# Router steps moved from in front of the residual to behind the division of attention, in the last pair steps

### What is the reference?

```python
x = x + jnp.tanh(g_xattn[0]) * _L0_xattn_ref(_layernorm(x), ctx_2048, Wq, Wg, bg, Wkv, Wo)
x = x + jnp.tanh(g_ffn[0]) * _L0_ffn_ref(_layernorm(x), gate_w, w1, w2, sw1, sw2)

# the attention: q, k through a feature map, no softmax over positions
kv_summary = jnp.einsum('bhsd,bhse->bhde', k, v)
z = 1.0 / (jnp.einsum('bhld,bhd->bhl', q, k_sum)[..., None] + EPS)
attn = jnp.einsum('bhld,bhde->bhle', q, kv_summary) * z
out = attn * gate @ Wo.T

# the router
scores = jax.nn.sigmoid(xf @ gate_w.T)
group_scores = jax.lax.top_k(sg, 2)[0].sum(axis=-1)
_, gidx = jax.lax.top_k(group_scores, 2)
masked = (sg * gmask[:, :, None]).reshape(N, E)
tw, ti = jax.lax.top_k(masked, 2)
tw = tw / (tw.sum(axis=-1, keepdims=True) + 1e-20)
```

### What was edited?

`step_of_pair` gets a third place for router work, `middle`, between `divide(i - 1)` and `key_features(i)`. Masking and first pick of chunk 0 go from the end of step 4 to the middle of step 5; the slots of chunk 0 from the end of step 5 to the middle of step 6; the group scores of chunk 1 from early to late in step 6; rewriting of the two columns of the second payload of chunk 0, and masking and first pick of chunk 1, to the middle of step 7. `place(1)` stays late in step 7. No instruction is added or removed.

```diff
-            def step_of_pair(i, early=None, late=None, counted=None):
+            def step_of_pair(i, middle=None, early=None, late=None):
...
                 elif not first:
                     divide(i - 1)
-                if counted is not None:
-                    read_places(counted)
+                if middle is not None:
+                    middle()
                 key_features(i, first)
...
-            step_of_pair(PAIRS - 4, lambda: group_scores(0), lambda: mask_and_pick(0))
-            step_of_pair(PAIRS - 3, lambda: pick_second(0), lambda: place(0))
-            step_of_pair(PAIRS - 2, lambda: group_scores(1), lambda: mask_and_pick(1))
-            second_payload(0)
-            step_of_pair(PAIRS - 1, lambda: pick_second(1), lambda: place(1))
+            def send_second_and_pick(sent, picked):
+                second_payload(sent)
+                mask_and_pick(picked)
+
+            step_of_pair(PAIRS - 4, early=lambda: group_scores(0))
+            step_of_pair(PAIRS - 3, lambda: mask_and_pick(0), lambda: pick_second(0), lambda: read_places(0))
+            step_of_pair(PAIRS - 2, lambda: slots(0), lambda: group_scores(1))
+            step_of_pair(PAIRS - 1, lambda: send_second_and_pick(0, 1), lambda: pick_second(1), lambda: place(1))
```

### What does the profiler show before the change?

How to read it: one execution, slowest core, us unless ns; L and a number is a source line. 1 busy time by engine, 2 the same in 40 slices (tenths; PEclk the granted TensorE clock), 3 DMA queues, 4 the chain that set the end, 5 groups by cost and what they waited for, 6 DMA issues and landing times.

```text
span 243.7 us, 4893 instructions
## 1 busy us (share of the span) xinstructions
PE 219.1 (90%) x1336; PEld 184.7 (76%) x1337; DVE 147.0 (60%) x436; ACT 109.1 (45%) x243; POOL 128.7 (53%) x169
## 2 busy tenths in 40 slices
PE   0787999999989999699999989999999999999950
PEld 0364889898968897685767768999999998989930
DVE  1755465454876859576886964444444566657760
ACT  0363648484828383625775443333333333333300
POOL 0965072626242683747577783644555456556560
PEclk9999999999999999999999999999999999999985
DMA  6793505050514075012032698856564777596331
GB/s 205 254 330 95 154 11 163 0 164 2 160 35 129 1 222 170 22 65 78 33 110 100 188 265 213 234 164 174 175 187 138 209 228 211 171 301 192 104 114 43
DMA packets 33567, 35.44 MB, mean 145 GB/s; under 512 B 4566, under 2 KB 31112, under 8 KB 33547
## 3 DMA queue, kind: packets, MB, share of 16 engines
q1 hardware_dynamic: 26912, 24.58, 35.6%
q0 software_dynamic: 3792, 8.43, 9.6%
q10 hardware_dynamic: 2843, 2.19, 2.9%
HBM read 22.41 MB, written 14.73 MB: 152 GB/s over the span
## 4 chain that ended last, share of the span: by engine, by line
PE 59%; DVE 15%; POOL 7%; DMA 6%; issue 6%; ACT 3%; SPq 2%; POOLq 1%; DVEq 0%; ACTq 0%
PE ps_nd L1451 11%; PE ps_o L1469 8%; PE ps_g L1469 8%; PE ps_kv L1460 4%; PE ps_o L1269 4%; PE ps_kv L1206 4%; POOL sent_rows L572 3%; DMA wkv_sb<-in_wkvT 3%; PE ps_kv L1217 2%; PE ps_t L1441 2%; PE ps_q L1441 2%; DMA xg<-sent_rows 2%; DVE stats L819 2%; PE ps_g L1229 2%; PE ps_q L1229 2%
## 5 line engine op out<-in xcount | busy, mean ns | idle before, releaser
L605 POOL DMA_INDIRECT expert_out<-y_sb,xg x47 | 49.0, 1043 | 37.5 <-DVE y_sb L1161 35.6
L1451 PE MATMUL ps_nd<-w_sb,xnT 128*128 (+1 forms) x188 | 35.8, 313 | 0.6 <-ACT xnT L792 0.6
L572 POOL DMA_INDIRECT sent_rows<-pay,slot_u x28 | 30.4, 1085 | 11.1 <-issue 7.1
L1153 DVE COPY xn<-ps_kv 88x256 f32<-88x256 f32 x47 | 19.7, 419 | 17.5 <-PE ps_kv L1460 17.5
L1451 PEld LDWEIGHTS ps_nd<-w_sb,xnT 128*128 128x128 f32 x188 | 28.2, 190 | 0.9 <-ACT early L739 0.8
L1469 PE MATMUL ps_o<-w_sb,xn 88*128 (+1 forms) x96 | 24.8, 381 | 0.0
L1469 PE MATMUL ps_g<-w_sb,xn 88*128 (+1 forms) x92 | 23.8, 380 | 0.0
L530 POOL TENSOR_TENSOR ctx_lo<-ctx_sb,ctx_hi 128x512 fp32r<-128x512 f32 x6 | 8.3, 1388 | 25.9 <-ACT ctx_hi L637 25.9
L799 ACT ACTIVATE h_sb<-ps_nd 128x176 f32<-128x176 f32 x47 | 14.9, 318 | 12.6 <-PE ps_nd L1451 12.6
L1161 DVE TENSOR_SCALAR y_sb<-ps_o,xg 128x256 f32<-128x256 f32 x24 | 11.6, 484 | 11.8 <-PE ps_o L1469 11.8
L792 ACT COPY xnT<-ps_q 128x256 f32<-128x256 f32 x24 | 8.9, 372 | 21.6 <-PE ps_q L1441 21.6
(11 more groups left out here) (194 smaller groups left out, 514.4 us busy)
## 6 DMA issues: line engine op xcount, KB each, us to landing
xg<-sent_rows SPq DMA_DIRECT2D x47, 129.0 KB, 2.8
w_sb<-in_w SPq DMA_DIRECT2D x32, 176.0 KB
early<-expert_out SPq DMA_DIRECT2D x16, 256.0 KB, 3.6
ctx_sb<-in_ctxT SPq DMA_DIRECT2D x8, 256.0 KB, 2.6
out_x<-x_all SPq DMA_DIRECT2D x8, 256.0 KB, 3.4
sent_rows<-pad_row SPq DMA_DIRECT2D x12, 129.0 KB, 3.7
early<-in_x SPq DMA_DIRECT2D x1, 1280.0 KB, 14.7
expert_out<-y_sb,xg POOLq DMA_INDIRECT x47, 3.2
```

The source lines that it names most:

```text
L572: pool.indirect_dma_start(sent_rows, bass.IndirectOffsetOnAxis(ap=slot_u[:, k, b:b + 1], axis=0), row, None).then_inc(s_sent[k][chunk], 16)
L605: pool.indirect_dma_start(expert_out, bass.IndirectOffsetOnAxis(ap=xg[:, t % RING, D:D + 1].bitcast(U32), axis=0), y_sb[:, t % YRING, :], ...
L1153: V.tensor_copy(hT[:, u % 2, :], ps_hT[u % 2]).then_inc(s_hT, 1)
L1451: last = mm(ps_h[u % 2], xgT[:, u % 2, k * P:(k + 1) * P], w1_sb[:, bass.ds(e * (KC * HID) + k * HID, HID)], start=(k == 0), stop=(k == KC ...
```

### How fast was the old version?

| what | before |
|---|---|
| median of 3 runs | 246.68 us |
| the profiled execution: its own time / its span | 245.64 us / 243.7 us |
| PE busy | 219.1 us (90%) |
| DVE busy | 147.0 us (60%) |
| ACT busy | 109.1 us (45%) |
| POOL busy | 128.7 us (53%) |
| chain that ended last | PE 59%, DVE 15%, POOL 7%, DMA 6% |

### What did the forecast say?

The prediction took the chain through VectorE in steps 4 to 7 as the bound: 3.23 us of closed TensorE waits less 0.5 us delay gives 2.7 us, so 246.68 becomes 244.0 us, between 242.5 and 246.2 us 8 times in 10.

### Faster or slower?

The edit saved 1.3% of the run time.

The changed kernel takes 242.78 us (median of 4 runs, 242.01 to 243.38); the kernel before, with one more run of it, 246.38 us (4 runs). The ratio is 0.9866 with a 95% interval of 0.9822 to 0.991, so 2.2 to 4.4 us are gained, 3.6 us by the medians. One thing on the change must be set right first: by the diff, the group scores of chunk 1 stay early in step 6, as they were. What moved is four things: the mask and first pick of chunk 0, those of chunk 1, the slots of chunk 0, and the rewriting of chunk 0's second payload.

The account below looks back on a forecast made before the run.

Parts of the forecast that it names:

- That the work fills idle time: VectorE, steps 4 to 7: masking and first pick, 2.56 us, move from in front of two residuals into 2.77 us of idling.
- The sum of the closed waits: TensorE, steps 5 and 7: waits of 0.98 and 1.70 us for the division, 0.55 us for the low part, together 3.23 us.
- The slots: Chunk 0, later slots: no gain counted; named only as holding GpSimd's sends and its low part for step 7.
- The toll of the new place: Step 5: masking beside GpSimd's low part grows to about 3.9 us, key features about 1.1 us late; 0.5 us taken off.
- That the gain reaches the end: Behind the loop: work hangs on the last steps through residual, router and sends, so the gain arrives whole.
- Step 7 has room: Step 7: more slack than step 5 for a late middle block, as its 1.70 us wait shows.
- The other side that was named: Both middle blocks collide with the low part, pushing work back 1.3 us or more: near 247.5 us; slower by over 0.3%: 0.07.

### Why was the prediction right, and which term was off?

**The main cause.** The change makes the kernel 3.6 us faster (246.38 to 242.78 us) because router work on VectorE no longer stands in front of three residuals: a mask and first pick of 2.56 us in front of two, the slots of chunk 0, some 0.9 us, in front of the one between. (The mask sets aside the experts outside a token's best groups; the slots are the rows of DRAM that a token's copies are sent to. The residual is followed by its statistics, and GpSimd's scale and low part follow those. The low part is a tensor less its rounded copy, which TensorE multiplies too.) So TensorE no longer waits for the division of attention (2.7 us in two waits before, none after) nor for GpSimd's low part (1.5 us in three waits before, none after). Where the mask and first pick were done twice, once at the old place and once at the new, with all other moves kept, the kernel took 246.64 us, and the waits in steps 5 and 7 were back, 2.4 and 1.2 us.

**That the work fills idle time.** The prediction said that the 2.56 us go where VectorE idles 2.77 us before the key features. That held in the main: VectorE's waits for the key features' inputs fell from 10.8 us in four to 3.8 us in two between 56 and 111 us. No work was removed, and VectorE is busy 146.3 us instead of 147.0.

**The sum of the closed waits.** The prediction added two waits for the division (0.98 and 1.70 us) and one for the low part (0.55 us) to 3.23 us. All three closed. Two more waits for the low part closed with them, 0.40 us in step 6 and 0.51 us in step 7, which the sum had left out: 4.14 us in all. This term was too small by 0.91 us.

**The slots, which the prediction put at nothing.** It spoke of two residuals only. The slots of chunk 0 stood in front of a third, and moving them is what closed the wait of 0.40 us in step 6. From the attention product of step 5 to that of step 6 TensorE took 12.12 us before and 11.49 us after. With the slots put back, that stretch took 12.12 us again (with the rewriting put back too), and with the masks done twice but the slots moved 11.47 us. So 0.63 of the 2.67 us that TensorE gained between the product of step 4 and the end of the loop are those of the slots; the masks and the rewriting gave 0.45 us up to step 5 and 1.58 us up to step 7. The group scores of chunk 1 did not move: they stand early in step 6 in both kernels.

**The toll of the new place.** The prediction let GpSimd's low part hold up a masking instruction in step 5, so that 2.56 us become 3.9 and the key features come 1.1 us late; it took off half of that, 0.5 us. (Its rows, 1.68 us less 0.19, give 4.05 us.) The mechanism was right and the sizes wrong. The masking instruction took 0.88 us, not 0.22: 0.66 us lost, and the key features started about 0.4 us after ScalarE's part was ready (74.25 against 73.84 us). The larger part, 1.1 us, was lost where the prediction hadn't looked: with the whole chain of step 5 earlier, the payload's instruction fell together with the next low part, of the context, and took 1.34 instead of 0.23 us. Before the change that payload ended just ahead of the low part. TensorE's waits for the masked summary grew from 0.30 to 1.73 us in step 5 and from 0 to 0.43 us in step 7, and one of 0.21 us for the key features opened in step 7: 2.07 us, not 0.5. With both low parts beside step 5 cut to one column in 256 the two instructions took 0.22 and 0.23 us, the wait of 1.73 us fell to 0.36, and the kernel took 240.71 us.

**The two errors against each other.** 4.14 less 2.07 us is 2.07 us by the waits as the profile brackets them; TensorE's segment from step 4 to the end of the loop became 2.67 us shorter (41.44 to 38.77 us), and where the 0.6 us between the two lie is not shown. That the prediction's 2.7 us agrees with the segment is luck: its two terms erred in opposite ways. The median shows 3.6 us, within the interval of 2.2 to 4.4 us; the part above 2.67 us isn't explained by any run. The clock may have a share in it: 13 later runs of the kernel before had a mean granted clock of 0.978 to 0.980 and were about 0.4 us slower in the median than 11 others at 0.983 or more, and all four of the changed kernel had 0.986 to 0.989.

**That the gain reaches the end.** The prediction had it carried whole through router and sends. From the end of the loop to the first expert rows it is 34.46 us before and 34.45 us after.

**The two chunks.** They are unequal. With chunk 1's mask and the rewriting alone moved the kernel took 243.51 us (ratio 0.9888, 0.9834 to 0.9942), with chunk 0's mask alone 245.15 us (0.9967, 0.9935 to 0.9999): step 5, where chunk 0's mask lands, gives most of its gain back to the two low parts. Step 7 has room, as the prediction said: its key features started 1.77 us after ScalarE's part was ready (100.39 against 98.62 us), and TensorE lost 0.64 us (0.21 and 0.43 us).

**The other side that was named.** Both masks colliding with the low part would have cost the gain. In step 7 it was not the mask that met the low part but the small cast ahead of it, 1.10 us instead of 0.15, after 0.57 us of waiting for chunk 0's rows to be sent. With chunk 1's mask and the rewriting alone moved the mask did meet it, one instruction taking 1.33 us instead of 0.22, and TensorE waited 0.44 us; so the collision in step 7 is real, and far too small to turn the result. The sends were not held up enough to matter: GpSimd began chunk 0's at 86.44 us, in the kernel before at 86.69.

**The smaller moves count.** With the two masks moved, and the slots and the rewriting of the second payload at their old places, the kernel took 244.24 us, 1.46 us above the whole change (1.08 us by its runs at the same granted clock). The rewriting in front of the division waited 1.97 us for the sends, and TensorE 1.12 us behind it; the slots in front of the residual cost 0.63 us of step 6.

### What carries over to other kernels?

On an engine that works in program order, look for side work in front of an instruction that another engine waits for, and for a gap just behind the last one; moving the work costs nothing if it fits, and its worth is the waits that it closes, to be read on the engine that bounds the step. Count every piece that leaves such a place, the small ones too: here 0.9 us of slots gave 0.63 us. Divide the segment at an instruction that stands once in each step, and each move shows in its own stretch. Then check the whole shifted chain, not just the moved block, for what will run beside it: here an instruction two blocks further on met a GpSimd operation and gave back more than the block that moved. Waits on DMAs that were hidden by lateness come out once the chain is early.

### What did the runs show of the hardware?

- Some VectorE instructions beside a GpSimd tensor operation of 1.3 us last until that one ends, however small they are. In the changed kernel a cast of 8 elements a partition took 1.08 us beside a low part, where 0.17 us is usual, and ended at 86.14 us against its 86.11; the others were a cast of 4 elements (1.10 us) and two instructions on two tensors in SBUF (0.88 and 1.34 us). A reduction (0.29 us at 71.73 us) ran beside a low part (71.50 to 72.84 us) at its usual time. The Trainium skill, page "SBUF — State Buffer", section "Who interferes with whom", has VectorE and GpSimd share a port pair that the first to issue takes for its whole instruction; it names VectorE instructions with two SBUF inputs as contending with a GpSimd instruction that reads SBUF, copies and casts as ones that can contend, and reductions on trn2 as never contending. On which instructions contend the rows agree; that the first to issue takes the pair no run here shows, for the next reason.
- The recorded starts don't tell who holds up whom. In the kernel before, a masking instruction recorded from 91.84 us lasted until 93.52 us, past a low part recorded from 92.15 to 93.42 us, although it is shown as starting first.
- It goes both ways: before the change the context's low part of step 5 took 1.89 us from 78.64 us, beside VectorE's query features (0.69 us from 78.70 us), and after it 1.29 us, while VectorE paid 1.1 us. GpSimd had time to spare there (it idled 2.55 us behind that low part in the changed kernel) and VectorE had not.
